# A state-space block in wider and per-sequence steps, with the next stage's first steps taken in its end

### What is the reference?

```python
x = x + _L0_attn_ref(_layernorm(x), ...)    # attention, 16 heads of 8
x = x + _L0_ffn_ref(_layernorm(x), ...)     # 6 layers: window attention (16 heads of 64) and gated feed-forward: stage "lb"
x = x + _L1_attn_ref(_layernorm(x), ...)    # the state-space block
x = x + _L1_ffn_ref(_layernorm(x), ...)     # 2 layers: window attention (8 heads of 64) and gated feed-forward: stage "ld"

# _L1_attn_ref: D_INNER 256, 4 heads of 64, state 64, 4 taps
zxbcdt = einsum('bld,ed->ble', u, in_proj_w)
z, xBC, dt = zxbcdt[..., :256], zxbcdt[..., 256:640], softplus(zxbcdt[..., 640:] + dt_bias)
xBC = silu(sum(xp[:, k:k + L, :] * conv_w[:, k] for k in range(4)) + conv_b)
x, Bm, Cm = xBC split in 256, 64, 64
X, Adt = x * dt, -exp(A_log) * dt
Y_diag = einsum('bclhn,bcshn,bhcls,bcshp->bclhp', Cc, Bc, exp(segsum(Adt)), Xc)
Y_off = einsum('bclhn,bchpn,bhcl->bclhp', Cc, states, exp(A_cumsum))   # states start at init_states
y = (Y_diag + Y_off + x * D) * silu(z)
y = y * rsqrt(mean(y * y) + EPS) * norm_w
return einsum('bld,ed->ble', y, out_proj_w)
```

### What does the change do?

- The state-space block's B and C channels (64 rows each) become one 128-row group, so the input projection, the copy and the convolution run over three groups instead of four.
- GpSimd's weighted triangles (`m_am`, `m_ab`) are made for four heads at a time: 6 instructions of 512 columns where there were 24 of 128. PE waits for them by sequence.
- The steps after the decay matrices (gate, squares, inverse root, scaling, transposes, output projection, residual add, layer norm, transposes back) are split by sequence and interleaved by hand on each engine. Products of B and C go to the PSUM banks `ops` and `acc` instead of `proj`.
- The masks and the first rotary tables of "ld" are made ahead of the block's end. The stages' `layers` functions become generators; VectorE and TensorE take the first steps of "ld" for sequence 0 while sequence 1 still passes through the layer norm.
- The four lists of "ld" are new. Those of "lb" are as they were; its masks are made before the wait for its input.

```diff
     "ld": {
         "pe": """
-            V0.0'' S1.1'' Q0.1' V0.1'' P1.0'' Q0.2' V1.0'' P1.1'' O0.0'' V1.1'' Q1.0' O1.0'' W0.0'' W1.0''
-            Q1.1' N0.0'' R0.0' R0.1' Q1.2' S0.0' B0.0'' F0.0'' F0.1'' S0.1' F0.2'' D0.0'' D0.1'' D0.2'' R1.0'
-            R1.1' Q0.0 P0.0' S1.0' P0.1'""",
+            Q0.1' V0.1'' P1.0'' Q0.2' P1.1'' V1.0'' O0.0'' V1.1'' Q1.0' O1.0'' W0.0'' W1.0'' Q1.1' R0.0'
+            N0.0'' R0.1' Q1.2' S0.0' B0.0'' S0.1' F0.0'' F0.1'' F0.2'' D0.0'' D0.1'' D0.2'' R1.0' R1.1' Q0.0
+            P0.0' S1.0' V0.0' P0.1' S1.1'""",
         "act": """
-            q0.1' p1.0'' e1.1'' v0.0' p1.1'' o0.0'' q1.0' o1.0'' x0.0'' q1.1' r0.0' r0.1' n0.0'' g0.0'' g0.1''
-            v1.0' g0.2'' e0.0' h0.0 r1.0' r1.1' q0.0 e0.1' p0.0' p0.1' e1.0'""",
+            e0.1'' v1.0'' e1.0'' p0.1'' q0.1' e1.1'' p1.0'' p1.1'' v0.0' o0.0'' q1.0' o1.0'' x0.0'' q1.1'
+            r0.0' r0.1' n0.0'' g0.0'' g0.1'' g0.2'' e0.0' h0.0 r1.0' r1.1' q0.0 p0.0'""",
         "dve": """
-            n0.0''' m1.1''' n0.1''' r0.1'' n1.0''' n1.1''' r1.0'' x0.0''' l0.0''' r1.1'' k0.0''' m0.0''
-            e0.0''' m0.1'' e0.1''' e0.2''' y0.0''' h0.0' r0.0' m1.0''""",
+            e0.1''' m0.0'' e0.2''' y0.0''' h0.0' m0.1'' r0.0' m1.0'' n0.0'' m1.1'' n0.1'' r0.1' n1.0'' n1.1''
+            r1.0' x0.0'' l0.0'' k0.0'' r1.1' e0.0''""",
         "pool": """
-            a0.0 i0.0 m0.0 a0.1 m0.1 s0.0' i1.0 a1.0 a1.1 m1.0 m1.1 t0.0""",
+            t0.0 s0.0''' a1.0'' i1.0'' a1.1'' m1.0'' m1.1'' a0.0' i0.0' m0.0' a0.1' m0.1'""",
     },
...
             pool.wait_ge(s.m_a_st, 1)
+            def weighted(dst, table, t):
+                heads = slice(t * M_HEADS, (t + 1) * M_HEADS)
+                pool.tensor_tensor(dst, table.rearrange("p (o k) -> p o k", o=1).to_broadcast([P, M_HEADS, P]),
+                                   m_a[:, heads].rearrange("p (h o) -> p h o", o=1).to_broadcast([P, M_HEADS, P]),
+                                   ALU.mult).then_inc(s.m_am_st, 1)
             for b in range(B):
-                for h in range(M_HEADS):
-                    for u in range(2):
-                        i = (2 * b + u) * M_HEADS + h
-                        pool.tensor_tensor(m_am[:, i, :], strict[:], m_a[:, i:i + 1].to_broadcast([P, P]), ALU.mult).then_inc(s.m_am_st, 1)
-                    pool.tensor_tensor(m_ab[:, b * M_HEADS + h, :], upper[:, 2 * P:3 * P], m_a[:, i:i + 1].to_broadcast([P, P]),
-                                       ALU.mult).then_inc(s.m_am_st, 1)
-            pool.wait_ge(s.m_ssr, T)
-            inverse_root(m_ss[:], 1.0 / M_INNER)
-            layer_norm_factor(4)
-            layers(ld, s.ld_c)
+                for u in range(2):
+                    t = 2 * b + u
+                    weighted(m_am[:, t * M_HEADS:(t + 1) * M_HEADS, :], strict[:], t)
+                weighted(m_ab[:, b * M_HEADS:(b + 1) * M_HEADS, :], upper[:, 2 * P:3 * P], 2 * b + 1)
+            first_tables(ld, s.ld_c)
+            for b in range(B):
+                pool.wait_ge(s.m_ssr, TS * (b + 1))
+                inverse_root(m_ss[:, TS * b:TS * (b + 1)], 1.0 / M_INNER, b)
+            for b in range(B):
+                pool.wait_ge(s.ln_stats, 4 + b)
+                inverse_root(ln_mv[:, TS * b:TS * (b + 1), 1], 1.0, b)
+            advance(layers(ld))
...
             decays(0)
-            for j in range(2):
+            for j in range(4):
                 conv_silu(j)
             for i in range(2):
                 act.wait_ge(s.m_zfull, i + 1)
                 act.activation(m_z[:, 2 * i:2 * i + 2, :], proj[i][:].rearrange("p (u n) -> p u n", u=2),
                                ACT.Silu).then_inc(s.m_z_st, 1)
-            for j in range(2, 4):
-                conv_silu(j)
             decays(1)
...
-            layers(ld, 2)
+            for b in range(B):
+                act.wait_ge(s.m_g, b + 1)
+                for t in range(TS * b, TS * (b + 1)):
...
+                act.wait_ge(s.m_yt, b + 1)
+                for j in range(2):
+                    last = act.activation(m_yT[:, j, b * S:(b + 1) * S], turn[b][:, j * S:(j + 1) * S], ACT.Copy, scale=m_nw[:, j:j + 1])
+                last.then_inc(s.m_yT_st, 1)
+            advance(layers(ld, (2, 3)))
...
-            for j in range(4):
-                r = P if j < 2 else M_STATE
+            for j in range(3):
...
                 dve.sem_inc(s.m_conv, 1)
-            for i in range(2):
...
-            for b in range(B):
...
+                link(dve.tensor_tensor(m_cb[:, b, :], (ops, acc)[b][:, 0:3 * P], upper[:], ALU.mult))
             def off(b):
...
-            for n in range(B * M_HEADS):
+            def decayed(n):
                 b = n // M_HEADS
                 dve.wait_ge(s.m_L_st, n + 1)
...
-                if n % M_HEADS == M_HEADS - 1:
-                    off(b)
-            for b in range(B):
+            def gated(b):
...
-                link(dve.tensor_tensor(y, y, m_z[:, 2 * b:2 * b + 2, :], ALU.mult))
-                dve.sem_inc(s.m_g, 2)
-            dve.wait_ge(s.m_ssr, T)
-            dve.wait_ge(s.rstd_ready, 4)
...
-            for t in range(T):
-                dve.tensor_scalar(m_y[:, t, :], m_y[:, t, :], rstd[:, t:t + 1], None, ALU.mult).then_inc(s.m_yn, 1)
-            dve.wait_ge(s.m_acc, 1)
-            link(dve.tensor_tensor(xT[:], acc[:], xT[:], ALU.add))
-            finish(4, 5)
...
-            layers(ld, s.ld_c)
+                dve.tensor_tensor(y, y, m_z[:, 2 * b:2 * b + 2, :], ALU.mult).then_inc(s.m_g, 1)
+            def scaled(b):
+                dve.wait_ge(s.m_ssr, TS * (b + 1))
+                dve.wait_ge(s.rstd_ready, 4 + b)
+                for t in range(TS * b, TS * (b + 1)):
+                    last = dve.tensor_scalar(m_y[:, t, :], m_y[:, t, :], rstd[:, t:t + 1], None, ALU.mult)
+                last.then_inc(s.m_yn, 1)
+            def added(b):
+                dve.wait_ge(s.m_acc, b + 1)
+                link(dve.tensor_tensor(seq(xT, b), (ops, acc)[b][:, 0:S], seq(xT, b), ALU.add))
+                dve.sem_inc(s.xT_ready, 1)
+                dve.tensor_scalar(seq(x_all, b), seq(xT, b), 1.0, None, ALU.mult)
...
+                dve.sem_inc(s.x_ready, 1)
+            inputs(0)
+            causal(0)
+            decayed(0)
+            decayed(1)
+            inputs(1)
+            causal(1)
+            decayed(2)
+            decayed(3)
+            off(0)
+            decayed(4)
+            gated(0)
+            decayed(5)
+            decayed(6)
+            scaled(0)
+            decayed(7)
+            off(1)
+            gated(1)
+            added(0)
+            stats(0)
+            scaled(1)
+            normed(0)
+            entered(0)
+            work = layers(ld)
+            advance(work, 1)
+            added(1)
+            stats(1)
+            advance(work, 1)
+            normed(1)
+            entered(1)
+            advance(work)
...
-            for bank, lo, n in ((proj[0], M_X, P), (proj[1], M_X + P, P), (sc[0], M_B, M_STATE), (sc[1], M_C, M_STATE)):
-                mm(bank[0:n, :], m_win[:, lo:lo + n], xnT[:]).then_inc(s.m_proj, 1)
...
+            for bank, lo in ((proj[0], M_X), (proj[1], M_X + P), (sc[0], M_B)):
+                mm(bank[:], m_win[:, lo:lo + P], xnT[:]).then_inc(s.m_proj, 1)
             pe.wait_ge(s.m_a_st, 1)
                 last = mm(o, U, av[t], start=(t % 2 == 0))
             last.then_inc(s.m_cumf, 1)
+            for i in range(2):
...
             def segments(n):
                 b, h = n // M_HEADS, n % M_HEADS
-                pe.wait_ge(s.m_am_st, 3 * (n + 1))
+                pe.wait_ge(s.m_am_st, 3 * (b + 1))
                 if n >= 2:
                     pe.wait_ge(s.m_L_st, n - 1)
...
-            pe.wait_ge(s.m_cin_st, 4)
+            pe.wait_ge(s.m_cin_st, 3)
             for i in range(2):
                 if i == 0:
                     pe.wait_ge(s.m_xc_st, 2)
             pe.wait_ge(s.m_xc_st, 4)
...
             for b in range(B):
...
-            for n in range(early, B * M_HEADS):
-                segments(n)
             def initial(b):
...
-            pe.wait_ge(s.m_ecum_st, 1)
-            for n in range(B * M_HEADS):
+            def output(n):
                 b, h = n // M_HEADS, n % M_HEADS
                 pe.wait_ge(s.m_M_st, n + 1)
+                pe.wait_ge(s.m_xdt_st, b + 1)
                 y = (ops, acc)[b]
...
                     initial(b)
-            pe.wait_ge(s.m_L_st, B * M_HEADS)
...
-            pe.wait_ge(s.m_yn, T)
-            for j in range(2):
-                for t in range(T):
-                    last = pe.transpose(turn[j][:, t * P:(t + 1) * P], m_y[:, t, j * P:(j + 1) * P], ident[:])
+            def turn_y(b):
+                pe.wait_ge(s.m_L_st, B * M_HEADS)
+                pe.wait_ge(s.m_yn, b + 1)
+                for j in range(2):
+                    for u in range(TS):
```

(122 more changed lines are left out.)

65 lines of the change are left out of this document (29 added, 36 removed).

### What does the profiler show before the change?

One profiled execution on the slowest core, in us unless ns is written; L12 is line 12 of the kernel. 1 busy time (PEld: TensorE's weight loads), 2 busy tenths in 40 slices (PEclk: granted clock), 3 DMA queues, 4 the chain that ended last, 5 costly groups with the idle time before them and its releaser, 6 DMA issues.

```text
span 781.9 us, 24346 instructions; the slowest of 8 cores (772.4 to 781.9 us)
## 1 busy us (share of the span) xinstructions
PE 653.6 (84%) x10002; PEld 449.0 (57%) x10002; DVE 504.7 (65%) x1067; ACT 404.6 (52%) x726; POOL 416.0 (53%) x767
## 2 busy tenths in 40 slices
PE   3998568999989999899989989988668656988985
PEld 1676325666566666566666656656545523665663
DVE  2446557787768787777777777866336644765842
ACT  1456125565656566466656565746237113575562
POOL 3000158767585768666868676756017017456530
PEclk9999879999999999999999999999769667999997
DMA  7200051122223222422141404111030020000000
GB/s 160 72 3 2 8 168 45 36 51 63 71 63 95 73 71 63 104 64 80 54 121 52 121 25 114 44 36 43 2 108 0 1 88 1 1 2 0 3 2 13
DMA packets 32302, 41.53 MB, mean 53 GB/s; under 512 B 5912, under 2 KB 19264, under 8 KB 32192
## 3 DMA queue, kind: packets, MB, share of 16 engines
q1 hardware_dynamic: 32192, 39.98, 18.7%
HBM read 22.13 MB, written 0.26 MB: 29 GB/s over the span
## 4 chain that ended last, share of the span: by engine, by line
PE 64%; DVE 14%; ACT 8%; issue 6%; POOL 6%; SPq 1%; DMA 1%; POOLq 0%; DVEq 0%; ACTq 0%
PE proj L1135 18%; PE acc L1135 11%; PE sc L1135 10%; PE turn L1135 6%; PE ops L1135 6%; PE turn L1258 3%; PE turn L1357 3%; PE turn L1306 2%; PE turn L1185 2%; DVE ssq L936 2%; DVE rcs L942 2%; PE acc L1139 2%; DVE rcs L943 1%; ACT oT L624 1%; ACT pbuf L624 1%
## 5 line engine op out<-in xcount | busy, mean ns | idle before, releaser
L1135 PE MATMUL proj<-wqkv,hT 128*128 128x512 f32 x336 | 186.6, 646 | 15.8 <-DVE rcs L943 9.5
L570 POOL TENSOR_TENSOR rcs<-rcs 128x512 f32<-128x512 f32 x112 | 141.7, 1272 | 79.1 <-DVE rcs L943 77.8
L583 POOL TENSOR_TENSOR rcs<-rcs,inv 128x512 f32<-128x512 f32 x112 | 114.9, 1049 | 1.6
L936 DVE TENSOR_REDUCE ssq<-region 128x8 f32<-128x512 f32 x112 | 75.7, 676 | 49.7 <-ACT region L675 27.9
L675 ACT ACTIVATE region<-proj 128x512 f32<-128x512 f32 x112 | 67.0, 598 | 51.5 <-PE proj L1135 51.2
L1135 PEld LDWEIGHTS proj<-wqkv,hT 128*128 128x128 f32 x336 | 55.2, 199 | 41.2 <-DVE rcs L943 19.2
L942 DVE TENSOR_TENSOR rcs<-proj,rots 128x512 f32<-128x512 f32 x112 | 76.2, 680 | 0.0
L943 DVE TENSOR_TENSOR rcs<-proj,rots 128x512 f32<-128x512 f32 x112 | 76.1, 679 | 0.0
L1258 PE MATMUL turn<-ident,rcs 128*128 128x128 f32 x448 | 65.9, 282 | 9.2 <-POOL rcs L583 9.1
L1258 PEld LDWEIGHTS turn<-ident,rcs 128*128 128x128 f32 x448 | 53.0, 144 | 34.1 <-POOL rcs L583 17.1
L624 ACT ACTIVATE oT<-turn 128x512 f32<-128x512 f32 x72 | 43.2, 600 | 55.0 <-PE turn L1357 54.2
(11 more groups left out here) (201 smaller groups left out, 1360.1 us busy)
## 6 DMA issues: line engine op xcount, KB each, us to landing
v_win<-v_tile SPq DMA_DIRECT2D x96, 130.0 KB, 2.4
wqkv<-in_L0f_wqkv SPq DMA_DIRECT2D x18, 512.0 KB, 4.3
v_win<-v_tile SPq DMA_DIRECT2D x72, 65.0 KB, 2.1
wo<-in_L0f_wo SPq DMA_DIRECT2D x6, 512.0 KB, 7.6
w<-in_L0f_w SPq DMA_DIRECT2D x6, 341.0 KB
wqkv<-in_L1f_wqkv SPq DMA_DIRECT2D x6, 256.0 KB, 4.4
rows<-in_lb_rows SPq DMA_DIRECT2D x6, 128.0 KB, 5.4
w<-in_L0f_w SPq DMA_DIRECT2D x6, 128.0 KB
```

The source lines that it names most:

```text
L570: pool.tensor_tensor(rc[k % 4], rc[k % 4], rs[k % 4], ALU.add).then_inc(c.summed, 1)
L583: pool.tensor_tensor(v, v, f, ALU.mult).then_inc(c.roped, 1)
L936: dve.tensor_reduce(ssq[:, u % 2, 8 * j:8 * j + 8], sq[k % 2].rearrange("p (h d) -> p h d", d=HD), AX_X, ALU.add).then_inc(c.sum_ready, 1)
L1135: return pe.matmul(o, l, r, start=start, stop=stop, skip_group_check=True)
```

### What were the times without the change?

| | |
|---|---|
| median of 3 runs | 785.2 us (784.33 to 787.82) |
| the profiled execution, its own time | 783.69 us |
| its span on the slowest core (7), and of all cores | 781.9 us, 772.4 to 781.9 us |
| mean granted TensorE clock of core 7 | 0.936 |
| busy over the span | PE 84%, DVE 65%, POOL 53%, ACT 52% |
| state-space block, add of its input (L1041) to the first projection of "ld" | 575.8 to 640.0 us |
| stage "ld" and the end | 640.0 to 781.9 us |

### What was predicted before the run?

Up to the first 20 us of "ld" a chain hopping between engines was taken as the bound, afterwards TensorE. 785.2 - 12 (start of "ld") - 1 (clock) - 1 ("lb" masks) - 1 ("ld" lists) gave about 770 us, range 763 to 778.

### Faster or slower?

New time over old: 0.9846, so faster.

The changed kernel takes 774.2 us (median; 771.97 us the fastest) against 785.0 us: 0.9846 of the time before, 95% interval 0.9802 to 0.989. The profiled execution took 772.59 us, with a span of 770.6 us on its slowest core (4).

A forecast was written before the change was run, and what follows sets the result against it.

The forecast's parts named there:

- -12 us where 'ld' gets going: From the state-space block to the start of "ld": "ld" would start near 628 instead of 640, -12 us.
- The front and the early masks: Before the outputs: shorter convolution and wide triangles, 1 us for both; masks off the chain before "ld", 0.88 us.
- the two for sequence 0 going alone: Gate to layer norm: sequence 0 skips waiting for sequence 1, some 5 us, and has half-wide steps, some 5 us.
- It no longer waits for sequence 1's outputs and gate, some 5 us.: At the block's gate: sequence 0 goes on without sequence 1's outputs and gate, saving some 5 us.
- Each of its steps is half as wide, 5 us.: Gate to projection: sequence 0's steps are half as wide, saving some 5 us of the 21.
- No engine is full: State-space block to first 20 us of "ld": no engine is full; a chain hopping between engines sets the end.
- Sequence 1 follows some 5 us later, but beside the first block's latency.: Entry into "ld": sequence 1 comes some 5 us after sequence 0, alongside the first block's latency.
- The new lists keep mostly the same cyclic order; I put them at -1.: In "ld": the new step lists keep mostly the same cyclic order, -1 us, with an uncertainty of 5.
- Three of twelve convolution steps go, some 2.5 us.: VectorE's convolution in the block: three of twelve steps, 9.87 us in all, go, some 2.5 us.
- Clock -1, masks of 'lb' -1.: Shorter slack stretch leaves less time at a granted clock of 0.72, about -1; earlier "lb" masks, up to -1.

### Why the prediction held, and which of its sizes were wrong

The forecast was 770 us, 763 to 778; measured were 774.2 us, so 10.8 us of gain where 15 were forecast. Direction and range held. Two of its sizes were wrong in opposite directions and partly cancelled, and one of its small terms had the wrong sign; that the time lies inside the range is in part luck. Times "after the start" below count from the add that makes the state-space block's input, on each core, as medians of the eight cores of one profiled execution.

**The cause of the gain.** From the state-space block's start to the end the time fell by 10.0 us (206.3 to 196.2), and two parts of the change carry it: the new step lists of "ld" (3.4 us when they alone are undone; 4.9 us when they are undone in a kernel without the split), and the split by sequence together with the overlap it allows (3.5 and 4.9 us in the same way). Together they are worth 8.3 us: with both undone the stretch is 204.6 us. The other 1.7 us are what the rest keeps: three-group convolution, order ahead of the outputs, early masks and tables; these were not taken apart.

**"-12 us where 'ld' gets going".** Too large: its first projection came 7.8 us earlier (64.2 to 56.4 us after the start), GpSimd's first rotation 7.3 (69.0 to 61.7). The front and the early masks, put at 1.9 us together, were near: with split and lists undone both points still came 1.5 us earlier. The failed terms are the two for sequence 0 going alone, 10 us put where 6.3 were measured at the first projection (62.7 without the split) and 5.8 at the first rotation.
- "It no longer waits for sequence 1's outputs and gate, some 5 us." Its gate came 39.4 us after the start, 42.1 without the split: 2.7 us. It still waits for sequence 1, in TensorE's order. Ahead of the gate its last output stood behind 3.20 us of decay-matrix matmuls for sequence 1 (and 2.07 us of its own initial states, at half the clock). Behind the gate its scaled y was ready 43.1 us after the start (slowest core), but its transposes started at 45.7, behind outputs and 2.07 us of initial states of sequence 1. When TensorE's order alone was altered so that these steps of sequence 0 went ahead, its gate came 1.8 us earlier, but its entry into "ld" 3.2 us later: now sequence 1's last output was late, and sequence 0's residual add stood behind sequence 1's gate in VectorE's order. In the changed kernel itself that second order costs nothing, as VectorE was done with the gate 0.34 us before sequence 0's projection ended.
- "Each of its steps is half as wide, 5 us." From sequence 0's gate to the first projection it took 17.0 us, 20.6 without the split: 3.6 us. The output projection is the plain case: 3.40 us for both sequences, at a granted clock of 0.57, and 2.04 for one, at 0.50.
- "No engine is full", and a chain of hops sets the end. This held before, where TensorE was busy 13.13 of the 17.5 us from 30.4 us after the start on; in the changed kernel it was busy 16.05 of them. The halves of the two sequences now queue for TensorE there.
- The clock was left out of these terms. TensorE was granted the lower level (0.50, 1.2 GHz) for most of the block's second half. In the kernel that has the split but no overlap, two cores at the same point ran 12 output matmuls in 1.55 us at 1.00 and in 2.78 us at 0.50, and the first rotation was 3.1 us earlier on the first. Before the drop in the changed kernel TensorE had been busy 0.86 us in a 2-us stretch (25.0 to 27.0 us after the start, slowest core). The Trainium skill, "TensorE: Matmul & The Clock Gate", section "What's actually happening", says that the granted clock is binary; the trace agrees, its 2-us stretches showing 0.50 or 1.00 save where it changes.

**"Sequence 1 follows some 5 us later, but beside the first block's latency."** Half true. It followed 8.1 us later (its entry into "ld" 62.5 us after the start, sequence 0's 54.5), and so 1.2 us later than both together do without the split (61.3). On most cores the overlap is what makes the split pay: with the split kept and the first steps of "ld" put behind sequence 1, the stretch is 199.5 us, against 199.7 with no split at all. This has the clock in it: without the overlap TensorE was at the lower level for 69.9 us of the stretch, not 59.6, and two of the eight cores, at the full clock for some 7 us more of the block than the others, needed only 196.3 us. How much of the 3.3 us comes through the clock is open. Of the 5.8 us gained at the first rotation 2.3 are gone by the end (134.5 us from there on, 132.2 without the split): 1.8 of them by the end of the first block of "ld" and 0.5 in the last one, while the two full turns between take 27.4 us each in both kernels. Which wait in the first block it is was not isolated.

**"The new lists keep mostly the same cyclic order; I put them at -1."** This is the largest miss in proportion: 3.4 to 4.9 us. The names moved by few places, but TensorE is busy nearly throughout a turn, so its short waits set the turn's length, and those moved with them. In one turn TensorE waited 3.6 us with the old lists, for VectorE's `fT` (0.82), for `hT` (0.71), for a gap of 0.76 ahead of the feed-forward matmuls; with the new ones 1.8 us. Blocks then end 27.4 us apart instead of 29.1 and 28.7. I had read "mostly the same order" off the lists; the busy 87.78 us in 100 of the kernel before said that up to 12 us of waiting were there to be had.

**"Three of twelve convolution steps go, some 2.5 us."** The steps went and the time rose, from 9.87 us for twelve to 11.80 for nine. With the triangles narrow again the nine took 7.38 us. So the wide GpSimd instructions cost VectorE 4.4 us. The end didn't feel it (196.0 against 196.2 us), since the fourth decay matrix, ahead of the convolution's silu in ScalarE's order, was done 1.7 us earlier with the wide form (8.7 us after the triangles' start, not 10.35).

**"Clock -1, masks of 'lb' -1."** The first was to come from less time at the lower clock. There was no less: from the block's start to the end TensorE had the lower level for 57.8 us before and for 59.6 us in the changed kernel (medians of the cores). The second can't be seen apart. The block's start varies by 10 us between cores of one execution, and its median over the versions that all have the early masks lies between 569.6 and 573.4 us, around the 571.5 before.

### What carries over to other kernels?

Splitting a serial block by sequence pays when the next stage can start on the first half; by itself it bought 0.2 us here on most cores, and 3.4 on the two that kept the full clock for longer. Before counting what a half no longer waits for, go through every engine's fixed order and look for the other half's steps ahead of it, and take the matmul durations from the clock level of that stretch. In a pipeline of turns, add up the bottleneck engine's waits in one turn and multiply by the turns: that is what an order is worth, however alike two lists look.

### What was not expected of the hardware?

VectorE and GpSimd slow each other instruction by instruction. A convolution step (two operands in SBUF, 128x512) took 1.3 to 1.5 us while GpSimd ran its 512-column multiplies, and 0.76 once it was through, in the chain of waits of the changed kernel:

```profile
590.49 1.42 DVE region L1101
...
594.83 1.42 DVE region L1101
...
596.39 1.54 DVE region L1101
597.95 0.76 DVE region L1101
598.74 0.76 DVE region L1101
```

Three GpSimd instructions: one of the wide multiplies in the changed kernel (core 4), one of the narrow ones in the kernel with narrow triangles (core 5), and a wide one of "ld" in the changed kernel (core 4), with VectorE idle:

```profile
594.21 1.48 POOL L623 TENSOR_TENSOR rcs<-upper,m_a 128x512 f32<-128x512 f32 x1
...
590.71 0.84 POOL L626 TENSOR_TENSOR rcs<-upper,m_a 128x128 f32<-128x128 f32 x1
...
646.05 1.26 POOL L583 TENSOR_TENSOR rcs<-rcs 128x512 f32<-128x512 f32 x1
```

Beside 128-column multiplies the nine steps took 7.38 us, some 0.82 each, and each GpSimd multiply 0.84, where one took 0.39 or 0.40 once VectorE was through. So the two engines kept one pace, one step to one instruction, at either width. The Trainium skill, "SBUF — State Buffer", section "SBUF: two separate sides", says that the port pair the two share is an exclusive lock held for the whole instruction. The trace agrees in that the length of one GpSimd instruction, not its work in all, set what VectorE lost; it doesn't show a full block, since a step beside a wide multiply took 1.42 us, less than the two take alone (0.76 for the step and 1.04 or 1.26 for the 512-column multiplies of "ld" with VectorE idle).
